# Another order of statements on all five engines, and 34 turns of the identity by TensorE, in a cross-attention and FFN kernel

**Profiler page.** How to read it: one execution, slowest core, us unless ns; L and a number is a source line. 1 busy time by engine, 2 the same in 40 slices (tenths; PEclk the granted TensorE clock), 3 DMA queues, 4 the chain that set the end, 5 groups by cost and what they waited for, 6 DMA issues and landing times.

```text
span 355.1 us, 6091 instructions; the slowest of 8 cores (353.1 to 355.2 us)
## 1 busy us (share of the span) xinstructions
PE 316.6 (89%) x2024; PEld 252.0 (71%) x2024; DVE 247.5 (70%) x417; ACT 255.9 (72%) x585; POOL 158.2 (45%) x148
## 2 busy tenths in 40 slices
PE   0464789899999999999899999888999999999994
PEld 0253577788788878888686767666888878888873
DVE  4765437896877767888877986687777675556563
ACT  6323389999999998989999764565765765565664
POOL 2225756222230505032000858687566685665640
PEclk9966869999999999999999999999999999999999
DMA  6928776989669483967400000000000030000003
GB/s 194 278 70 129 131 119 91 148 135 133 123 97 142 68 134 67 124 186 143 58 23 3 0 2 0 0 2 0 2 0 2 0 120 0 0 3 0 1 0 118
DMA packets 14254, 25.25 MB, mean 71 GB/s; under 512 B 2064, under 2 KB 3344, under 8 KB 14096
## 3 DMA queue, kind: packets, MB, share of 16 engines
q1 hardware_dynamic: 14224, 24.88, 36.9%
HBM read 10.19 MB, written 2.10 MB: 35 GB/s over the span
## 4 chain that ended last, share of the span: by engine, by line
PE 71%; DVE 9%; POOL 7%; ACT 7%; issue 5%; DMA 1%; SPq 0%; ACTq 0%; DVEq 0%; POOLq 0%
PE et_ps L1845 7%; PE misc_a L1117 6%; PE misc_c L1117 6%; PE et_ps L1128 6%; PE misc_b L1117 6%; PE scores L1827 6%; PE scores L1828 6%; PE av_ps L1204 4%; PE scores L1182 4%; PE misc_b L1845 3%; PE av_ps L1845 3%; PE misc_a L1827 3%; PE misc_a L1828 3%; POOL part L1606 3%; PE misc_c L1128 3%
## 5 line engine op out<-in xcount | busy, mean ns | idle before, releaser
L1606 POOL TENSOR_TENSOR part<-part 128x512 f32<-128x512 f32 x43 | 59.2, 1380 | 48.7 <-DVE part L1751 48.7
L473 ACT ACTIVATE e<-scores,shift 128x128 f32<-128x128 f32 x256 | 73.7, 398 | 5.0 <-DVE shift L853 4.7
L1751 DVE SCALAR_TENSOR_TENSOR part<-scores,gu_scale_columns,part 128x512 f32<-128x512 f32 x58 | 43.2, 749 | 27.0 <-ACT part L1668 25.6
L1668 ACT ACTIVATE part<-scores,gu_scale_columns 128x512 f32<-128x512 f32 x58 | 39.8, 687 | 28.8 <-PE scores L1828 28.7
L853 DVE TENSOR_REDUCE shift<-scores 128x4 f32<-128x512 f32 x64 | 43.2, 684 | 9.1 <-PE scores L1182 9.1
L1827 PE MATMUL scores<-zT,w_gu 128*128 128x512 f32 x116 | 46.8, 403 | 2.1 <-DVE part L1751 1.7
L1828 PE MATMUL scores<-zT,w_gu 128*128 128x512 f32 x116 | 45.3, 390 | 0.0
L1613 POOL TENSOR_TENSOR h<-part,h 128x512 fp32r<-128x512 f32 x21 | 28.4, 1350 | 29.6 <-ACT h L1691 29.6
L482 ACT ACTIVATE et<-et_ps 128x512 f32<-128x512 f32 x64 | 39.1, 632 | 2.4 <-PE et_ps L1128 1.6
L1128 PE MATMUL et_ps<-ident,e 128*128 128x128 f32 x256 | 39.4, 279 | 0.8 <-ACT e L473 0.8
L1845 PE MATMUL et_ps<-w_dn,h 128*128 128x512 f32 x132 | 37.1, 393 | 1.4 <-POOL h L1613 1.4
(11 more groups left out here) (137 smaller groups left out, 627.5 us busy)
## 6 DMA issues: line engine op xcount, KB each, us to landing
kstack<-kT SPq DMA_DIRECT2D x48, 128.0 KB, 4.6
qstack<-qT SPq DMA_DIRECT2D x24, 256.0 KB, 5.8
x_all<-in_x SPq DMA_DIRECT2D x8, 256.0 KB, 6.0
out<-x_all SPq DMA_DIRECT2D x8, 256.0 KB, 2.1
dn_scale<-in_L_ffn_down_scales SPq DMA_DIRECT2D x1, 1408.0 KB, 6.3
packed<-in_L_ffn_gate_up_packed SPq DMA_DIRECT2D x5, 256.0 KB, 5.9
ctx<-in_ctx SPq DMA_DIRECT2D x8, 128.0 KB, 4.6
wkv_raw<-in_L_xattn_Wkv SPq DMA_DIRECT2D x2, 512.0 KB, 8.5
```

The costliest lines, as they stand in the source:

```text
L473: last = act.activation(b.e[u % 2][:, i * P:(i + 1) * P], S[u % 2][:, i * P:(i + 1) * P], ACT.Exp, bias=b.shift[u % 2][:, i:i + 1])
L1606: engine.tensor_tensor(x[:, :], x[:, :], b.part[kind][1][i % RING][:, :], ALU.add).then_inc(sem.up_added if kind else sem.gate_added, 1)
L1668: act.activation(part[:, :], bank[:, :], ACT.Copy, scale=scale).then_inc(sem.act_scaled, 1)
L1751: dve.scalar_tensor_tensor(out=part[:, :], in0=bank[:, :], scalar=scale, in1=part[:, :], op0=ALU.mult, op1=ALU.add).then_inc(sem.dve_scale ...
```

**Timings so far.**

| | before |
|---|---|
| median of 3 runs | 356.73 us (356.54 to 357.38) |
| the profiled execution's own time | 357.79 us |
| its span, slowest core | 355.1 us (cores 353.1 to 355.2) |
| TensorE busy | 316.6 us (89%) |
| VectorE busy | 247.5 us (70%) |
| ScalarE busy | 255.9 us (72%) |
| GpSimd busy | 158.2 us (45%) |
| mean granted TensorE clock of the cores | 0.970 to 0.988 |

**Task.**

```python
q = (layernorm(x) @ Wq).reshape(b, n, 32, 16)
k, v = jnp.split(ctx @ Wkv, 2, axis=-1)            # each reshaped to 32 heads of 16
q = apply_axial_rope(q, pos_map)
k = apply_axial_rope(k, ctx_pos_map)
w = jax.nn.softmax(jnp.einsum('bqhd,bkhd->bhqk', q, k) * 0.25, axis=-1)
x = x + jnp.einsum('bhqk,bkhd->bqhd', w, v).reshape(b, n, 512) @ Wout + bout

w_gu, w_down = dequant_fp4(gate_up), dequant_fp4(down)   # 4-bit words, a scale per 128 inputs
gate, up = split(layernorm(x) @ w_gu.T)                  # 2 x 1408
y = (silu(gate) * up) @ w_down.T
x = x + y / sqrt(mean(y * y) + 1e-6)
# x: (64, 128, 512) f32, ctx: (64, 128, 256) f32
```

**Change tried.** No statement of the attention or the FFN is taken out or changed in itself; each engine's list is written in another order. TensorE's list also gets a new function, `keep_busy(n)`, which turns the identity n times into the bank of `values` and signals nobody: 16, 6, 6 and 6 times. In the diff below the start is whole and the rest is cut.

```diff
@@ block.sync @@
+            sp.dma_start(tmp.wkv[:, :, DIM:2 * DIM], ...).then_inc(sem.wv_loaded, 16)
+            load_ctx(1)
             load_piece(0)
+            sp.dma_start(b.gu_scale[:, :, :], A_gus).then_inc(sem.gu_scale_loaded, 16)
+            load_x(4)
+            sp.dma_start(tmp.wo[:, :, :], ...).then_inc(sem.wo_loaded, 16)
             load_x(1)
             load_x(2)
+            load_ctx(2)
             load_x(3)
-            sp.dma_start(tmp.wkv[:, :, DIM:2 * DIM], ...).then_inc(sem.wv_loaded, 16)
-            sp.dma_start(tmp.wo[:, :, :], ...).then_inc(sem.wo_loaded, 16)
-            load_ctx(1)
-            sp.dma_start(b.gu_scale[:, :, :], A_gus).then_inc(sem.gu_scale_loaded, 16)
...
@@ block.gpsimd @@
+            ctx_lo(0)
             rstd(0)
-            ctx_lo(0)
-            set_values()
+            set_zeros()
             rope_add_k(0)
+            value_weight_low(0)
+            value_weight_low(1)
             rstd(1)
             rope_add_q(0)
-            value_weight_low(0)
-            value_weight_low(1)
+            rstd(2)
             out_weight_low(0)
+            out_weight_low(1)
             ctx_lo(1)
-            rstd(2)
-            out_weight_low(1)
-            out_weight_low(2)
+            set_values()
             rope_add_q(1)
             rope_add_k(1)
+            rstd(3)
+            out_weight_low(2)
             out_weight_low(3)
-            set_zeros()
...
@@ block.scalar @@
             ctx_hi(0)
+            sine_tables()
             exponential_table()
-            sine_tables()
             weight_high(K_PARTS[0])
             weight_high(K_PARTS[1])
-            x_hi(0)
             weight_high(Q_PARTS[0], SOFTMAX_SCALE)
             weight_high(Q_PARTS[1], SOFTMAX_SCALE)
             weight_high(Q_PARTS[2], SOFTMAX_SCALE)
+            x_hi(0)
             weight_high(Q_PARTS[3], SOFTMAX_SCALE)
+            weight_high(V_PARTS[0])
             k_hi(0)
...
@@ block.vector @@
+            set_zeros()
             angles()
             stats(0)
             mean_variance(0)
-            set_zeros()
             normalise(0)
             key_weight_low(0)
             key_weight_low(1)
-            x_lo(0)
-            rope_k(0)
             query_weight_low(0)
             query_weight_low(1)
             query_weight_low(2)
+            x_lo(0)
             query_weight_low(3)
-            spread_nibbles(0)
-            join_signs(0)
+            rope_k(0)
             stats(1)
+            rope_q(0)
             mean_variance(1)
-            rope_q(0)
-            normalise(1)
             stats(2)
             k_lo(0)
+            normalise(1)
+            spread_nibbles(0)
+            q_lo(0)
+            join_signs(0)
             mean_variance(2)
-            q_lo(0)
+            x_lo(1)
             stats(3)
-            x_lo(1)
...
@@ block.tensor @@
+            def keep_busy(n):
+
+                for _ in range(n):
+                    nc.tensor.transpose(ps.av[:, 0:P], c.ident[:, :], c.ident[:, :])
...
             q_project(0, 1)
+            keep_busy(16)
             q_transpose(0)
+            v_project(0)
             x_transpose(1)
-            v_project(0)
+            keep_busy(6)
             q_project(1, 0)
             q_project(1, 1)
+            keep_busy(6)
             k_project(1)
+            q_transpose(1)
             scores(0, 0)
             scores(0, 1)
-            q_transpose(1)
+            keep_busy(6)
+            k_transpose(1)
+            e_transpose(0, 0)
             scores(0, 2)
-            e_transpose(0, 0)
             scores(0, 3)
             e_transpose(0, 1)
-            k_transpose(1)
+            x_transpose(2)
             values(0, 0)
+            v_project(1)
...
```

More of the change, by code:

```diff
@@ L548, in _ @@
             exps(0, 1)
+            k_hi(1)
             et_copy(0, 0)
             exps(0, 2)
-            k_hi(1)
+            x_hi(2)
             exps(0, 3)
-            gu_copy(0)
+            ctx_hi(2)
             et_copy(0, 1)
             et_copy(0, 2)
-            x_hi(2)
             v_copy(1)
+            exps(0, 4)
+            gu_copy(0)
             gu_copy(1)
-            ctx_hi(2)
-            exps(0, 4)
+            exps(0, 5)
             et_copy(0, 3)
-            exps(0, 5)
-            av_copy(0, 0)
             et_copy(0, 4)
             exps(0, 6)
+            av_copy(0, 0)
             et_copy(0, 5)
@@ L575, in _ @@
                 exps(t, 1)
+                av_copy(t - 1, 1)
                 exps(t, 2)
-                av_copy(t - 1, 1)
+                x_hi(t + 2)
                 et_copy(t, 0)
-                x_hi(t + 2)
+                v_copy(t + 1)
+                et_copy(t, 1)
+                exps(t, 3)
                 gu_copy(2 * t)
                 ctx_hi(t + 2)
-                et_copy(t, 1)
-                gu_copy(2 * t + 1)
-                exps(t, 3)
+                et_copy(t, 2)
                 exps(t, 4)
-                v_copy(t + 1)
-                et_copy(t, 2)
+                et_copy(t, 3)
+                exps(t, 5)
                 attn_hi(t - 1)
[L589 to L592, removed]
                 av_copy(t, 0)
@@ L595, in _ @@
                 et_copy(t, 5)
+                exps(t, 6)
+                q_hi(t + 2)
+                gu_copy(2 * t + 1)
                 exps(t, 7)
+                exps(t + 1, 0)
                 et_copy(t, 6)
                 k_hi(t + 2)
-                exps(t + 1, 0)
+            exps(5, 1)
             et_copy(4, 7)
-            exps(5, 1)
             exps(5, 2)
             et_copy(5, 0)
+            x_hi(7)
+            exps(5, 3)
             et_copy(5, 1)
+            ctx_hi(7)
             av_copy(4, 1)
-            exps(5, 3)
@@ L608, in _ @@
[L608 to L610 removed]
             exps(5, 4)
+            gu_copy(10)
             et_copy(5, 2)
[L613 removed]
+            et_copy(5, 3)
+            v_copy(6)
             exps(5, 5)
[L615 to L617 removed]
             av_copy(5, 0)
[L619 removed]
             et_copy(5, 4)
             et_copy(5, 5)
+            exps(5, 6)
             exps(5, 7)
+            attn_hi(4)
             q_hi(7)
@@ L656, in _ @@
+            attn_hi(5)
+            et_copy(6, 5)
+            down_high(0)
+            exps(6, 7)
+            v_copy(7)
+            norm.high(act, 0, 0, 1)
+            et_copy(6, 6)
+            et_copy(6, 7)
+            exps(7, 0)
+            exps(7, 1)
+            av_copy(6, 1)
+            et_copy(7, 0)
+            exps(7, 2)
+            norm.high(act, 0, 0, 2)
             et_copy(7, 1)
             exps(7, 3)
-            down_high(0)
+            et_copy(7, 2)
             exps(7, 4)
-            et_copy(7, 2)
@@ L661, in _ @@
             attn_hi(6)
             et_copy(7, 3)
+            exps(7, 5)
+            av_copy(7, 0)
+            exps(7, 6)
             et_copy(7, 4)
-            exps(7, 5)
-            exps(7, 6)
+            norm.high(act, 0, 0, 3)
+            exps(7, 7)
             et_copy(7, 5)
-            av_copy(7, 0)
-            exps(7, 7)
+            down_high(1)
             f.act_scaled(act, 0, 0, 0, 0)
-            down_high(1)
             f.act_scaled(act, 0, 0, 0, 2)
@@ L673, in _ @@
             et_copy(7, 7)
+            down_high(2)
+            av_copy(7, 1)
             f.act_scaled(act, 0, 0, 1, 0)
-            av_copy(7, 1)
             f.act_scaled(act, 0, 0, 1, 2)
+            down_high(3)
             f.act_scaled(act, 0, 1, 0, 0)
@@ L943, in _ @@
             q_lo(1)
-            maxima(0, 2)
-            maxima(0, 3)
-            k_lo(1)
             normalise(2)
             mean_variance(3)
+            maxima(0, 2)
+            k_lo(1)
+            maxima(0, 3)
             x_lo(2)
@@ L953, in _ @@
             maxima(0, 6)
+            rope_k(2)
+            stats(4)
             maxima(0, 7)
-            stats(4)
-            rope_k(2)
             q_lo(2)
             maxima(1, 0)
+            normalise(3)
+            mean_variance(4)
             maxima(1, 1)
+            maxima(1, 2)
             k_lo(2)
-            maxima(1, 2)
-            normalise(3)
             spread_nibbles(1)
-            mean_variance(4)
             join_signs(1)
@@ L985, in _ @@
                 normalise(t + 3)
+                maxima(t + 1, 1)
+                maxima(t + 1, 2)
                 if t + 4 < tiles:
@@ L1002, in _ @@
             maxima(5, 5)
-            spread_nibbles(6)
-            maxima(5, 6)
-            divide(4, 1)
-            rope_q(7)
-            maxima(5, 7)
-            maxima(6, 0)
-            attn_lo(4)
-            rope_k(7)
-            norm.mean_variance(dve, 0)
-            q_lo(7)
-            maxima(6, 1)
-            join_signs(6)
-            maxima(6, 2)
+            norm.mean_variance(dve, 0)
+            maxima(5, 6)
+            rope_q(7)
+            divide(4, 1)
+            maxima(5, 7)
+            rope_k(7)
+            maxima(6, 0)
+            maxima(6, 1)
+            attn_lo(4)
```

(159 more changed lines are left out.)

183 lines of the change are left out of this document (80 added, 103 removed).

**Outcome.** The edit saved 4.5% of the run time.

The changed kernel takes 341.1 us (median of 4 runs, 340.57 to 342.48) beside 357.06 us of the kernel before on the same chip (with a fourth run), a ratio of 0.9552 (95% interval 0.9509 to 0.9594): 16.0 us faster. The forecast had been 351.2 us, between 347.5 and 355.0.

What follows compares the result with a forecast made beforehand. TensorE was taken as the limit through most of the kernel, VectorE's chain at the start. Start -4, turns +1.5, clock -2.5 and FFN -0.5 summed to -5.5 us: 351.2 us, between 347.5 and 355.0.

Steps and rivals of the forecast that it cites:

- the size of the loss in the FFN rounds: First FFN rounds: TensorE idles 3.1 us of 30, hanging on GpSimd; new order could change 1 us either way, 0.5 gained.
- 4 us of earlier scores: Start: first query projection 4.5 us earlier, of which 4 us is kept at the first scores.
- 2.5 us of clock: Work between 30 and 50 us: TensorE's granted clock should stay full, gaining about 2.5 us.
- 1.5 us for the turns: TensorE's gaps at the start: 34 identity turns are 3.7 to 7.4 us of work, mostly hidden; 1.5 us charged.
- The step that took 3.47 us off the chain: Start, VectorE: clearing the key stack first, while waiting for the positions, takes 3.47 us off the chain.
- the other half of the argument: Start, VectorE: the rotation of k (1.3 us) is put behind the query weights, for which the first query projection waits.
- The opposite case: Start gains nothing as first tiles wait for later loads; half clock, some 4 us of turns on TensorE's path: 360 us.

Runs made afterwards that it cites:

- new tail alone: Kernel before with only the lists behind the loop (attention of tiles 5 to 7, first seven FFN rounds) in the new order, no turns: 349.45 us, ratio 0.979.

**Why the prediction was wrong.**

**The outcome and its main cause.** The kernel became 16.0 us faster (341.1 against 357.06 us), where 5.5 to 5.9 were forecast. The largest single part, and the one that was missed, lies behind the attention: six FFN rounds with the same matmuls at the full clock took 45.6 us before and 38.8 us after. With only the lists behind the loop in the new order the kernel took 349.45 us, 7.8 us less than before, and those rounds took 38.8 us. With only the start in the new order it took 351.99 us, 5.3 us less, and they stayed at 45.6 us. What stretched them is where the engines make the down weights: putting only the 18 statements that make them at their new places brought the rounds from 45.6 to 40.0 us, though other losses made that kernel slower as a whole, and putting only them back in the changed kernel brought the rounds from 38.8 to 42.4 us.

**The step that failed: the size of the loss in the FFN rounds.** The prediction read TensorE's idle time in these rounds as 3.1 us of 30 and took 0.5 us of gain, with 1 us at most either way; measured were 6.8 us. That the rounds hang on GpSimd it read rightly, as the chain below shows, but idle time was the wrong number for what that costs. From 210 to 240 us TensorE did 113 matmuls before and 138 after, both at the full clock. At the pace of after (30 us for 138) the 113 are worth 24.6 us, so 5.4 us of that window were lost, and not 3.1. One stop of TensorE before the change shows where the rest hides:

```profile
213.05 0.50 PE L1827 MATMUL scores<-zT,w_gu 128*128 128x512 f32 x1 [0.73 <-DVE part L1751]
```

At full pace such a matmul is shown as busy for 0.39 us, and the next starts only 0.23 us behind it. At a stop this overlap is missing, and the first matmul behind it is shown with 0.50 us, its successor 0.34 us later. So each stop costs about 0.3 us more than the idle time that the profile shows for it. The loss was visible before the change was made: the weight loads of that window were busy 20.12 us of 30. The Trainium skill, Perfetto Trace Analysis, section Identifying the Most-Contended Engine, says that matmul busy time is a poor measure of how far TensorE is from its limit and that the busy share of the weight loads is a better one. The trace agrees: matmul busy went from 26.94 to 30.00 us, a ratio of 0.90, and the weight loads from 20.12 to 24.62, a ratio of 0.82, which is that of the matmuls done (113 to 138).

The prediction also put nothing on what lies between the start and the FFN, as TensorE waits little there. In the changed kernel the loop over the tiles gave 1.3 us and the attention of the last tiles 2.3 us.

**Why these rounds were slow.** In the kernel before, the chain of waits in these rounds runs through VectorE and GpSimd. Lines of that chain (start us, us, what), before the change:

```profile
208.12 3.49 POOL part L1606 x2
...
215.62 2.36 POOL w_dn L130
...
219.27 1.77 DVE part L1760
...
221.77 2.19 POOL h L1613
...
224.01 0.96 PE et_ps L1845 x3
...
233.73 2.30 DVE part L1760
...
236.76 1.62 POOL h L1613
238.38 3.96 POOL part L1606 x2
242.36 1.77 DVE part L1760
```

L1760 is VectorE's product of gate and up, 0.68 us at its median. It took 1.77, 2.30 and 1.77 us, 3.8 us above the median in sum. GpSimd's steps on the chain are long too: at their shortest an addition of halves (L1606) and a low part of h (L1613) take 1.3 us each, so the chain's four additions and two low parts are some 3.5 us longer than that. And one low part of the down weights (2.36 us at 215.62) stands on the chain as plain work. The three together are more than the 6.8 us, because in the new order these rounds end up at TensorE's own pace. GpSimd's timeline shows what ran at the long products:

```profile
217.92 2.56 POOL L1606 TENSOR_TENSOR part<-part 128x512 f32<-128x512 f32 x2
...
233.06 2.41 POOL L130 TENSOR_TENSOR w_dn<-fw,w_dn 128x1024 fp32r<-128x1024 f32 x1
...
238.34 5.23 POOL L1606 TENSOR_TENSOR part<-part 128x512 f32<-128x512 f32 x3
```

GpSimd's instructions end at 220.48, 235.47 and 243.57 us, and VectorE's products end at 221.04, 236.03 and 244.13, each 0.56 us later, as if VectorE had done its work when GpSimd let go. The Trainium skill, SBUF — State Buffer, section Who interferes with whom, says that the two share a pair of ports to that memory as an exclusive lock, and that a VectorE instruction with two inputs in it is held by a GpSimd instruction that reads it. By that rule the trace agrees, three times with the same 0.56 us. It happened the other way too: the low part of h at 221.77 took 2.19 us instead of 1.3, and VectorE had begun a scaled product of the down weights (1.21 us) 0.15 us before it. Such a hold is a coincidence of times and so a matter of order: in the changed kernel all 22 products take 0.68 to 0.70 us. The longest product and the six rounds, over all runs:

| kernel | longest product of gate and up | FFN rounds 2 to 8 |
|---|---|---|
| before | 2.29 us | 45.6 us |
| new start alone | 2.29 us | 45.6 us |
| GpSimd's two low parts earlier | 2.30 us | 44.7 us |
| changed, down weights at old places | 1.44 us | 42.4 us |
| before, down weights at new places | 0.69 us | 40.0 us |
| new tail alone | 0.69 us | 38.8 us |
| changed, without turns | 0.69 us | 38.7 us |
| changed | 0.70 us | 38.8 us |

Long products and slow rounds go together, but not in proportion. With GpSimd's two low parts earlier the same three products were long and the rounds 0.9 us shorter; with the down weights back at their old places a single product was 0.75 us above the median and the rounds 3.6 us longer. So the held products are a part of the loss and not all of it. Shown is that the places of the 18 statements that make the down weights decide on most of it, 5.6 of the 6.8 us in the old order and 3.6 in the new. How much of that is their own time on VectorE, ScalarE and GpSimd and how much the holding of one engine by the other is only read from the traces; no run changed one of the two and left the other.

**Moving those statements alone was no gain.** In the old order the same move made the kernel 5.4 us slower (362.67 us): up to FFN round 2 11.0 us were lost for 5.6 us gained behind it. VectorE made scaled down weights ahead of work that TensorE waited for, 2.31 and 2.62 us long, and behind each wait TensorE ran for some 6 us at a granted clock of 0.50. And moving only GpSimd's first two low parts, the place that looked most like a backlog, gave 358.34 us. The gain is one of the lists of all engines together.

**The start: near in its sum, partly by luck.** The prediction counted 4 us of earlier scores, 2.5 us of clock, less 1.5 us for the turns, 5.0 us in sum; the new start alone gave 5.3. But the first scores came only 2.8 us earlier on the profiled cores (40.6 to 37.8), and without the turns the changed kernel took 3.0 us more. Taking these 3.0 us off the 5.3 leaves some 2.3 us for the order of the start by itself (an estimate), not 4, and 3.0 for the turns and the clock together, not 1. The step that took 3.47 us off the chain, because VectorE clears its key stack while it waits for the positions, did not hold. The clearing did run early, from 1.66 us on, but it took until 5.1 us, so VectorE began on the positions at 5.05 us instead of 4.07. And GpSimd's clearing of the other key stack now stood right in front of the first normalisation. From the timeline of the changed kernel:

```profile
8.91 3.51 POOL L302 MEMSET kstack<- 96x4096 uint32 x1
9.00 3.70 DVE L791 TENSOR_SCALAR kr<-x_all,mv,rstd 128x512 f32<-128x512 f32 x1 [0.94 <-POOL rstd L275]
```

The normalisation took 3.70 us instead of 0.36 and ended at 12.70 us, 0.28 us after GpSimd's clearing, so the first turn of x started at 12.84 us and not at 11.90. It is 3.70 us in all the runs with the new start and 0.36 in all those with the old. What did bring the first query projection forward by 3.8 us (20.78 to 16.96) is the other half of the argument: the low parts of the query weights no longer stand behind the rotation of k, for which VectorE had waited 1.62 us and then worked 1.3 us. Those four low parts also took less themselves, 2.6 us instead of 3.55, where GpSimd's addition to k had run beside them, and a wait of 0.71 us ahead of the rotation is gone.

**The turns of the identity: right in direction.** They were charged with 1.5 us and credited with 2.5 us of clock, 1 us net. Without them the kernel took 344.08 us, 3.0 us more by the medians, with intervals that overlap by a little; the median core's span grew by 1.6 us (338.1 to 339.7). At the first scores of tile 1 seven cores lost between 0.0 and 3.2 us and one gained 0.5; the prediction reckoned on one core and left out that the slowest of eight is timed. The turns don't hold the clock everywhere: in two other kernels with the same start and turns it was 0.83 from 35 to 45 us on one and on three of eight cores.

**The opposite case** that the prediction named (the start gains nothing and the turns lie on TensorE's path, 360 us) did not come; the loads of x did become the wait of the start (VectorE waited 3.78 us for x of tile 1), but behind the first query projection.

**What to carry to other kernels.**

When TensorE looks full, count its matmuls per stretch against a stretch that runs undisturbed (here 113 against 138 in 30 us), or look at its weight loads, before you say that a new order has little to win. Look for instructions of VectorE and GpSimd that are far above the median of their own shape, and for what the other of the two did at that moment: those are losses that order alone can remove, and they can also be made anew, as the 3.70 us normalisation shows. A good order of five lists isn't a sum of moves: one group of statements cost 5.4 us when it alone was moved to its new places, and 8.4 us when it alone was moved back. In both mixtures a wait of TensorE of 2.3 to 3.1 us was followed by some 6 us at half the clock, so look at the granted clock behind a new wait before you judge the move.

**What was unexpected of the hardware.**

- VectorE was held until the end of a GpSimd instruction that had started before it: a product of 0.68 us took up to 2.30 us, and a normalisation of 0.36 us took 3.70 us beside a clearing of 3.51 us. The clearing by VectorE itself was not held: it took 3.47 us in both kernels, before with GpSimd's clearing of the value buffers (1.84 us from 8.75 us on) in the middle of it.
- The granted clock at the start differs between cores that run the same program: from 35 to 45 us it was 0.83 to 0.87 on three of the eight and 1.00 on the others without the turns of the identity, and 1.00 on all eight in the changed kernel. With the turns the first scores of tile 0 start at 36.9 or 37.0 us on seven cores and at 37.8 us on one, before between 39.1 and 40.6 us.
- In the middle of a kernel that otherwise runs at 1.00 the clock fell to one half behind single waits of TensorE: 0.50 from 208 to 214 us behind one of 2.62 us, and 0.50 from 178 to 184 us behind one of 3.12 us.
